# Two-layer graph attention on eight cores: a third quarter's epilogue given to ScalarE and GpSimd, and four engine programs reordered

**Profiler page.** How to read it: one execution, slowest core, us unless ns; L and a number is a source line. 1 busy time by engine, 2 the same in 40 slices (tenths; PEclk the granted TensorE clock), 3 DMA queues, 4 the chain that set the end, 5 groups by cost and what they waited for, 6 DMA issues and landing times. The chain is left out here.

```text
span 128.5 us, 2694 instructions; the slowest of 8 cores (127.2 to 128.5 us)
## 1 busy us (share of the span) xinstructions
PE 114.3 (89%) x964; PEld 79.9 (62%) x964; DVE 108.3 (84%) x234; ACT 92.4 (72%) x162; POOL 55.0 (43%) x57
## 2 busy tenths in 40 slices
PE   6996989999999999999999999988896579799950
PEld 6975855765454555555744656456775469699840
DVE  6497689879886986989998999847997999999682
ACT  3158698998899989958989979835525150889970
POOL 5003999001997629950035402130000271999700
PEclk9999999999999999999999999999999999999999
DMA  3899999209920000000000000000000000000022
GB/s 66 204 334 273 318 357 218 52 3 165 135 34 0 0 5 0 0 0 5 0 3 0 0 5 0 0 8 0 3 0 0 5 0 0 0 0 0 5 84 82
DMA packets 3470, 7.59 MB, mean 59 GB/s; under 512 B 384, under 2 KB 1664, under 8 KB 3456
## 3 DMA queue, kind: packets, MB, share of 16 engines
q1 hardware_dynamic: 3312, 7.28, 23.0%
q10 hardware_dynamic: 144, 0.13, 0.5%
HBM read 5.31 MB, written 0.52 MB: 45 GB/s over the span
## 5 line engine op out<-in xcount | busy, mean ns | idle before, releaser
L466 POOL TENSOR_TENSOR gathered<-gathered,scaled 128x512 f32<-128x512 f32 x11 | 14.5, 1315 | 35.8 <-DVE scaled L686 35.7
L668 DVE SCALAR_TENSOR_TENSOR probs<-score,cap 128x1024 f32<-128x1024 f32 x20 | 24.1, 1219 | 3.5 <-ACT score L538 3.3
L889 PE MATMUL score<-query_stack,key_stack 128*128 128x256 f32 x128 | 25.0, 320 | 0.6 <-DVE probs L668 0.6
L889 PEld LDWEIGHTS score<-query_stack,key_stack 128*128 128x128 f32 x128 | 18.7, 190 | 9.4 <-issue 5.1
L483 POOL TENSOR_TENSOR adj_raw<-adj_raw,see_t 128x512 f32<-128x512 f32 x11 | 13.9, 1285 | 20.6 <-DVE adj_raw L771 20.5
L538 ACT ACTIVATE score<-score,bound 128x1024 f32<-128x1024 f32 x20 | 21.5, 1084 | 0.9 <-PE score L889 0.7
L934 PE MATMUL work<-probs,value 128*32 128x256 f32 x256 | 19.9, 385 | 0.0
L571 ACT ACTIVATE adj_raw<-adj_raw,wh 128x512 f32<-128x512 f32 x16 | 10.9, 718 | 8.7 <-DVE adj_raw L777 7.5
L930 PE MATMUL work<-probs,ones 128*32 128x512 f32 x128 | 16.9, 600 | 0.0
L987 PE MATMUL score<-wh,adj_raw 128*128 128x130 f32 x128 | 16.0, 281 | 1.0 <-ACT adj_raw L571 0.9
L987 PEld LDWEIGHTS score<-wh,adj_raw 128*128 128x128 f32 x128 | 14.9, 191 | 2.0 <-ACT adj_raw L571 1.6
(11 more groups left out here) (117 smaller groups left out, 186.2 us busy)
## 6 DMA issues: line engine op xcount, KB each, us to landing
adj_raw<-adj_t SPq DMA_DIRECT2D x8, 512.0 KB, 11.9
query_stack<-query_parts SPq DMA_DIRECT2D x4, 256.0 KB, 6.6
query_stack<-query_parts SPq DMA_DIRECT2D x4, 128.0 KB, 6.7
out<-gat_above SPq DMA_DIRECT2D x4, 128.0 KB, 2.0
w_in<-weights SPq DMA_DIRECT2D x1, 449.0 KB, 10.0
x_in<-x SPq DMA_DIRECT2D x1, 384.0 KB, 5.6
w_in<-weights ACTq DMA_DIRECT2D x1, 129.5 KB, 4.1
x_in<-x SPq DMA_DIRECT2D x1, 128.0 KB, 4.0
```

The source lines that it names most:

```text
L466: nc.gpsimd.tensor_tensor(gathered[:, q % 2], gathered[:, q % 2], scaled[:, k % 2], ALU.add).then_inc(added, 1)
L668: nc.vector.scalar_tensor_tensor(out=probs[:, k % KEPT], in0=score[:, k % 2], scalar=LOW_OF_HIGH, in1=caps, op0=ALU.max, op1=ALU.min).then ...
L889: last = nc.tensor.matmul(score[:, k % 2, h, :], key_stack[:, h, c * P:(c + 1) * P], query_stack[:, h, of_quarter(q)], start=h % 2 == 0 or ...
```

**Old kernel.**

| what | before |
|---|---|
| time, median of 3 (lowest to highest) | 130.31 us (130.10 to 130.97) |
| the profiled execution's own time | 130.24 us |
| its span on the slowest core (core 5) | 128.5 us |
| spans of the eight cores | 127.2 to 128.5 us |
| busy: TensorE, VectorE, ScalarE, GpSimd | 114.3, 108.3, 92.4, 55.0 us |
| granted TensorE clock of core 5 | 1.0 |

**Reference program.**

```python
h = relu(layernorm(x))
# layer 0: 4 heads of 32, over all 1024 nodes
scores = clip(q @ k.T / sqrt(32), -10, 10); scores = where(adj == 0, -10, scores)
out = softmax(scores) @ v ; out = out @ Wo.T + bo + h
x = x + layernorm(out) * gamma + beta
# layer 1: one head
h = relu(layernorm(x)); Wh = h @ W
e = leaky_relu((Wh @ a1)[:, None] + (Wh @ a2)[None, :], 0.2)
e = where((adj > 0) | eye, e, -inf)
x = x + elu(softmax(e) @ Wh)
```

**Change tried.** For the third quarter of the output (k = 2) the positive part (`above`) goes from VectorE to ScalarE and the sum with x1 (`with_x1`) from VectorE to GpSimd, as for the first two quarters. The four programs are given in a new order; apart from the pieces that change engine, and the number of `warm` products on TensorE, they hold the same work.

```diff
--- before.py
+++ after.py
@@ -49,8 +49,8 @@
 SPREAD_SLOTS = (0, 1, 4, 5, 6, 8, 10)
 SPREAD_FROM = {"spread_key": (0, 2), "spread_query": (6, 7)}
 CONSTS = 9
-X1_ON_POOL = 2
-ABOVE_BY_SCALAR = 2
+X1_ON_POOL = 3
+ABOVE_BY_SCALAR = 3
 HIDDEN_BY_TENSOR = (3, 5, 7)
 UNUSED = 2
 SEE_T_BY = "spspspsp"
@@ -103,36 +103,36 @@
 
 PROGRAM = {
     "tensor": """
-        warm*14 turn_x warm*3 query key warm*1 turn_x spread_query spread_key*2 value spread_query key query scores*2
-        turn_x value spread_key*2 key attend*2 scores*2 spread_key*4 query value scores*2 attend*2 scores*2 attend
-        weights attend scores attend scores bias_row attend scores attend scores attend scores attend scores attend
-        scores attend scores attend scores*2 attend*2 scores attend project scores*2 attend scores attend scores attend
-        scores project scores attend*2 scores attend*2 scores attend*2 turn_z scores*2 attend project scores attend
-        scores turn_z scores to_row attend to_row attend*2 wh attend warm*1 project warm*2 wh flip_last warm*1 turn_z
-        to_row flip*2 flip_last wh flip warm*1 flip turn_z flip_last warm*1 to_row warm*1 wh warm*1 flip flip_last
-        base_row near_row flip*2 warm*6 flip warm*6 share*3 near_row base_row share*17
+        warm*12 turn_x warm*2 query key turn_x spread_query spread_key*2 spread_query key query scores*2 value turn_x
+        value spread_key*2 key attend*2 scores*2 spread_key*3 value spread_key query attend scores attend scores*2
+        attend weights scores attend scores bias_row scores attend*2 scores attend scores attend scores*2 attend*2
+        scores*2 attend*2 scores project attend scores attend scores attend scores attend scores*2 attend*2 project
+        scores*2 attend*2 scores turn_z scores attend*2 scores attend scores attend scores attend scores project attend
+        turn_z scores*2 to_row attend*2 to_row attend*2 wh warm*2 project flip wh turn_z flip_last warm*1 to_row flip
+        wh flip_last flip*2 turn_z warm*1 flip_last to_row warm*3 wh flip_last flip warm*1 flip base_row near_row flip
+        warm*5 flip warm*8 share*3 base_row near_row share*17
         """,
     "scalar": """
-        rstd_x turn_x rstd_x query key turn_x spread_query rstd_x spread_key see_t value key query exp*2 turn_x
-        spread_key value see_t key log inverse exp spread_key exp spread_key see_t query value exp*2 log inverse exp*2
-        weights log inverse exp*2 log inverse exp see_t exp log exp inverse exp log inverse exp*2 log inverse exp*2 log
-        inverse exp*3 log rstd_y exp*2 inverse log inverse exp*2 log inverse exp rstd_z log inverse exp rstd_y log
-        turn_z inverse exp*2 rstd_z exp log inverse turn_z exp to_row exp to_row rstd_y log inverse wh log inverse
-        rstd_z wh rstd_y turn_z to_row flip_last rstd_z wh flip_last turn_z wh flip_last*2 base_row gat_exp*4 base_row
-        gat_exp*6 below gat_exp above gat_exp above gat_exp*4 below*3
+        rstd_x turn_x rstd_x query key see_t turn_x rstd_x spread_query spread_key key query exp value exp turn_x value
+        spread_key see_t key log inverse exp*2 spread_key*2 query value exp log inverse exp*2 weights exp log inverse
+        exp*2 see_t log exp inverse exp log exp inverse exp log inverse exp*2 log inverse exp see_t exp rstd_y log exp
+        inverse exp log rstd_z inverse exp*2 log inverse exp*2 log inverse exp*2 log rstd_y exp inverse turn_z exp log
+        exp*2 rstd_z log inverse*2 turn_z exp*2 to_row rstd_y log inverse to_row log inverse wh rstd_z wh rstd_y turn_z
+        to_row flip_last rstd_z flip_last wh turn_z flip_last*2 wh base_row gat_exp*5 base_row gat_exp*5 below
+        gat_exp*3 above gat_exp above gat_exp*2 below above below*2
         """,
     "vector": """
-        stats_x norm_x stats_x*2 norm_x query key cap*2 spread_key spread_query cap query key clip*2 cap spread_key cap
-        key gather clip spread_key cap spread_key cap query clip*2 cap gather clip*3 gather clip*2 gather clip*3 gather
-        bias_row clip gather plus_bias clip*2 gather clip*2 gather clip res stats_y clip*2 plus_bias*2 clip x1 clip
-        gather res stats_z clip gather clip gather clip stats_y norm_z gather clip x1 clip stats_z clip norm_z res clip
-        stats_y gather*2 clip*2 x1 gather*2 stats_z res norm_z stats_y x1 stats_z peaks*2 norm_z peaks*6 row_shift
-        peaks leaky peaks leaky hide leaky peaks leaky*2 peaks*5 row_shift leaky hide leaky*3 hide leaky*4 gat_inverse
-        leaky hide leaky gat_inverse leaky hide out gat_inverse out above gat_inverse with_x1 out above with_x1 out
+        stats_x norm_x stats_x*2 norm_x query key cap*2 spread_key spread_query query key clip*2 spread_key cap*2 key
+        gather cap*2 spread_key clip spread_key clip query cap clip cap gather clip*3 gather clip*2 bias_row clip
+        plus_bias gather clip*3 gather plus_bias gather clip*2 gather res clip stats_y clip x1 clip stats_z gather clip
+        gather clip*2 res plus_bias norm_z gather clip stats_y clip gather clip*2 x1 clip gather clip stats_z clip res
+        norm_z stats_y clip gather*2 clip*2 x1 gather stats_z gather res norm_z stats_y x1 stats_z peaks*2 norm_z
+        peaks*7 row_shift peaks leaky*2 peaks leaky hide leaky*2 peaks*5 hide row_shift leaky*5 hide leaky*3
+        gat_inverse*2 leaky hide leaky*2 hide gat_inverse out*2 gat_inverse out above with_x1 out
         """,
     "pool": """
-        norm_x see_t plus_beta diagonal_t see_t add see_t plus_beta add*2 diagonal_t*2 plus_beta diagonal_t add
-        diagonal_t*2 see_t add diagonal_t add*2 diagonal_t add*4 hide*11 with_x1*2
+        norm_x plus_beta see_t plus_beta diagonal_t*2 add diagonal_t see_t*2 diagonal_t add diagonal_t add*2 see_t
+        add*4 diagonal_t add diagonal_t plus_beta add*2 diagonal_t hide*11 with_x1*3
         """,
 }
```

**Predicted.** With TensorE, ScalarE and VectorE nearly full in attention, time was to be won where a chain engine waits: 0.6 + 0.6 + 0.4 = 1.6 us, less 0.3, so 130.3 - 1.3 = 129.0 us, range 127.3 to 131.2.

**Outcome.** The kernel needs nearly the same time, 0.48% less.

The changed kernel took 129.82 us (median of 22, lowest 128.98) against 130.41 us of the kernel before in the same comparison: the ratio is 0.9952, interval 0.9929 to 0.9975, so it is faster by about 0.6 us. Forecast were 1.3 us. Two of the 22 executions count as slow, the profiled one and one of 141.99 us with four cores of one die at clocks of 0.82 to 0.88, and are left out of the ratio.

A forecast was written before the change was run, and what follows sets the result against it.

The forecast's parts named there:

- The opening: Before attention: second query spread and first scores ahead of the value product win 0.6 us of TensorE's 1.22 us wait.
- The third quarter's positive part: Output's third quarter: moving it should be worth nothing; ScalarE done at about 124.0, just ahead of fourth quarter's cut at 124.10.
- The hand-over after the last attend: After attention: without the 0.72 us wh product ahead of the last attend, the last gather comes about 0.6 us earlier.
- The ninth peak ahead of the row shift: Second layer: it leaves another peak to fill VectorE's 0.46 us wait for the base row, winning 0.4 us.
- ScalarE's positive parts between the last exponentials: On ScalarE, between the last exponentials: their new place was counted as a loss of 0.3 us.
- The middle of attention: Rival: new order opens bubbles, about 0.2 us in each of 16 steps, giving 132.2 us; slower by over 1%: 0.14.

**Why the kernel is faster, and why by less than forecast.**

The main cause of the gain is the opening: TensorE makes the second query spread and the first scores ahead of the value product, and the new order of attention behind them lets this lead through. Counted from VectorE's statistics of the second piece of x, on the median of the eight cores, the first scores come 1.1 us earlier (6.33 us instead of 7.47), everything behind them takes the same in sum (111.56 us), and the last output comes 1.2 us earlier (117.86 us instead of 119.03). With the old opening put back into the changed kernel, its four further `warm` products included, the whole gain was gone: 1.0029 of the time before, interval 0.9992 to 1.0067. With these four products alone put back the gain stayed (0.9950). The metric shows 0.6 us, since it is the slowest of eight cores.

That 1.2 us on the median core lies near the 1.3 us of the forecast is luck. The opening gave about twice the 0.6 us that was counted for it, and all the rest, counted at 0.7 us, gave nothing: attention became 0.34 us shorter and the second layer 0.34 us longer.

Point by point:

- **The third quarter's positive part is worth nothing: right.** Moved alone, with its sum with x1, it gave a ratio of 1.0008 (0.9983 to 1.0033), and the end from the last share to the last output stayed at 2.44 us. ScalarE and GpSimd were done with it just before the fourth quarter's cut, which sets the end.
- **The opening, forecast at 0.6 us of the 1.22 us that TensorE waited ahead of the value product: the cause was right, the size was not, and it does not stand alone.** In the changed kernel it brings 1.1 us to a median core. Put alone into the kernel before it brings nothing (0.9997), because attention then takes 73.68 us instead of 72.75. Of these 0.93 us 0.67 lie between the first attend and the first residual sum (37.08 us instead of 36.41): VectorE's third mask conversion, which had filled a wait, stands in a full round behind the first clips and holds back the third piece of the keys. In one execution with VectorE's order kept, this stretch was back at 36.41 us, but VectorE waited 0.5 to 2.1 us for that mask's load instead. The forecast added the terms as if each stood by itself; it is the new order of the rest that lets the lead through (attention takes 72.41 us behind the new opening and 72.33 behind the old, where with the old rest it takes 73.68 and 72.75). Which of its pieces do so was not tested. The Trainium skill, page "TensorE: Matmul & The Clock Gate", Part 2, "Step-by-step", says that matmuls stay in program order and only weight loads are pulled ahead; the trace agrees: spread and scores behind the value product waited with it, and came earlier once put ahead of it.
- **The hand-over after the last attend, forecast at 0.6 us: this step failed.** The forecast was that the last gather comes 0.6 us earlier once the last attend stands ahead of the wh product, and that it is on the chain. Put alone into the kernel before, the change did start the last gather 0.6 us earlier, but the chain then ran elsewhere: it left 0.22 us at the fourth quarter's residual sum and nothing that the time shows (1.0014, interval 0.9982 to 1.0045). The projection's first half takes GpSimd's sum over the pairs before, which came no earlier (70.32 us after the first scores, before 70.34), and a bank that ScalarE's wh copy frees, which now comes after ScalarE's last log (70.38 us, before 68.75). So the projection started 0.02 us earlier. In the changed kernel the sum ends at 70.04 us and the copy, the later of the two, at 70.27. The forecast followed the log and the gather, and did not look at what else the projection waits for.
- **The ninth peak ahead of the row shift, forecast at 0.4 us: this step failed.** The peak left to fill VectorE's wait of 0.46 us ahead of the first unit waited itself, 0.20 us for TensorE's flip, and the first unit still 0.27 us behind it (core 3): together as long as before. From the fourth quarter's residual sum to the first unit it takes 12.85 us instead of 12.09, with one peak of 0.95 us more in it, from there to the end of the last unit 18.40 instead of 19.26: in sum 0.1 us won, and 0.04 us at the end of the last masked unit. From the first unit to the last VectorE had been idle for only 0.23 us in the kernel before, so there was little else to win.
- **ScalarE's positive parts between the last exponentials, forecast to cost 0.3 us: they cost 0.19 us.** The last exponential ends 1.54 us after the last masked unit instead of 1.17. With the first two quarters' parts put back to their old place it was 1.35 us, and 38.96 us from the residual sum to the last output, where the changed kernel has 39.15 and the one before 38.81. The other 0.15 us of the second layer's loss is not placed.
- **The middle of attention, forecast to stay: nearly right.** The bubbles that were feared, 0.2 us in each of 16 steps, did not come: with the old opening and the new rest, the stretch from the first scores to the residual sum is 0.42 us shorter. What the hand-over has of it was not tested in this order; by itself, in the old one, it was 0.22 us.

What the forecast left out is the step from a core to eight. A median core won 1.2 us in the profiled executions, the time 0.6. On one chip the median of all core spans fell from 128.30 to 127.50 us (with the four warm products put back) while that of the slowest core fell from 128.95 to 128.65; on another from 128.30 to 127.10, and from 129.00 to 128.55 (with the positive parts put back). Two ways in which a single core falls behind are shown. Its TensorE clock falls to half in the opening: the changed kernel's core 5 had TensorE busy for 0.38 of 2 us, then its granted clock fell to 0.50, and its first scores came 7.48 us after x, where cores 0, 1, 2, 3, 6 and 7 took 6.10 to 6.34. And the mask conversion ahead of ScalarE's second turn waits for a late load: 2.01 us on one core, whose first scores came after 8.54 us.

The single executions tell how much the clock can have cost. Of the 20 of the changed kernel that the ratio counts, 7 had a slowest core with a mean clock below 0.985, and a median of 130.62 us; the median of the other 13 was 129.53 us, 0.9 us under the 130.41 of the kernel before. So by this estimate about half of what the metric lost against the median core goes with the clock. It comes from sorting executions and not from a run that held the clock, and a mean does not tell where in the span it fell; the share of the late mask is open. In the kernel before such slowest cores were rarer: 3 of 26 counted executions on one chip, 4 of 28 on another. The four warm products that the change removed are not shown to be it: put back, they left the ratio at 0.9950, and 6 of 12 executions had such a core; taken out of the kernel before, they cost 0.4 us (1.0032, interval 1.0001 to 1.0062).

**What to carry to other kernels.**

A piece taken out of a wait has to go somewhere: before counting the wait as won, look whether it held work of another engine, and where that work lands. A piece moved into a wait may have to wait itself. Before counting a producer's earlier end, list all that its consumer waits for: here two other ends held the projection where it was. When programs of several engines are reordered together, the parts do not add; test a part alone and the whole without that part, and cut the timelines at a few marks, which told 0.1 us apart here where the time told 0.4. Where the metric is the slowest of several cores, a gain on the median core is not yet a gain in the time.

**What was not expected of the hardware.**

TensorE's granted clock fell in the opening of single cores after a stretch with little work, to 0.50 on core 5 of the changed kernel, the lower of its two levels (1.2 of 2.4 GHz). Core 3 of the same execution had TensorE busy for 0.58 of 2 us in the same stretch and kept 1.00; so the same program loses the clock on one core and not on the other. In the ten profiled executions six cores lost it in the opening. All six began the statistics of the second piece of x at 7.34 us or later, but twelve cores that began them as late kept the clock, so a late load alone does not decide it; what does is not shown. The Trainium skill, page "TensorE: Matmul & The Clock Gate", Part 1, "What's actually happening", says that the lower clock is the default and activity lifts it; the trace agrees as far as it shows the fall after little activity.
